# A four-layer cross-attention chain on one core: narrow-layer query projections issued one half slot earlier

## The chip, the cores and the metric

The kernel runs on one core of one Trainium2 chip. The metric is the device time of one execution in microseconds. The kernel before was run twice beside its profiled execution.

## The reference

Four cross-attention layers work in sequence on one activation x of 8 batches x 128 tokens x 128 channels. All four attend to the same context of 8 x 128 keys x 256 channels. Layers 0 and 3 are the narrow ones (16 heads of 8 channels, 4 key/value heads, RMS norm of the input in front); layers 1 and 2 are the wide ones (16 heads of 64 channels, no norm, a bias on four key columns).

```python
# layers 0 and 3 (narrow)
xn = rmsnorm(x, norm_w)                       # inv = rsqrt(mean(x*x) + 1e-5)
q = (xn @ wq).reshape(B, T, 16, 8)
k, v = cond @ wk, cond @ wv                   # 4 heads of 8
attn = softmax(q k^T / sqrt(8))
x = x + (attn v) @ wo
# layers 1 and 2 (wide)
q, k, v = x @ Wq, ctx @ Wk, ctx @ Wv          # 16 heads of 64
attn = softmax(q k^T / 8 + col_bias)
x = (attn v) @ Wo + bo + x
```

## The kernel before

**Jobs and halves.** One job is one layer of one batch; there are 32. `ROWS` and `JOBS` put them in this order: jobs 0 to 3 are layer 0 of batches 0 to 3, jobs 4 to 11 are layers 1 and 2 of these batches, jobs 12 to 15 layer 3. Jobs 16 to 31 are the same for batches 4 to 7: 16 to 19 layer 0, 20 to 27 wide, 28 to 31 layer 3. So the narrow jobs are 0 to 3, 12 to 19 and 28 to 31. Each job has two halves of 8 heads: half o is half h of job n, with o = 2n + h. An even o is a job's first half, an odd o its second. Every engine has its own program, written out by hand, that runs `half` for o = 0 to 67, and the engines meet by semaphores alone. In what follows "half 31" on an engine is the piece of its program for o = 31.

**TensorE, half o** (`half` in the tensor block). First come the scores of o into two PSUM banks (`scores`, L785 for narrow jobs, L798 for wide ones), then the weighted values of o - 3 (`weighted_values`; for a narrow job only once, in the even half, L832), the transposes of the probabilities of o - 2 (L811), the projections of the context that the table `FILLS` puts into this half (keys and values for later jobs, L673 to L675), the query projection of the next job (`queries`), and in even halves the output projection of job n - 2 (L861). For a narrow next job `queries` does its work in the even half only: qn = wn * x (L757), and beside it, into two further columns of the same bank, the mean of the squares of x (L758). It waits for `q_read` (the one bank q_ps has been read) and for `sq_ready` (the squares are made).

**VectorE, half o.** In odd halves the residual of job n - 2 comes first (L618 or L620). Then four maxima per side of the scores (`scores_out`, L592; a custom instruction that also copies the scores to SBUF), with the reciprocals of the row sums of half o - 1, side 1, between the two sides (`inverse_sums`, L599). After them `outputs_out` (the weighted values, to SBUF), and, in an odd half in front of a narrow job, `narrow_queries`: the mean square (L571), the queries rounded (qn_hi, L573) and what rounding left of them (qn_lo, L575). Then the transposed probabilities of o - 2 go to SBUF (L603) and the reciprocals of half o, side 0, are made.

**ScalarE, half o.** Exponentials, four per side (L468), the copies of projections out of PSUM, and for narrow jobs one side of the transposed probabilities (L485).

**GpSimd, half o.** `normalise` for side 0 and side 1 (L361), each waiting for its reciprocals; those of side 1 are made by VectorE in its half o + 1. Behind them stand, in this order, the smaller things for narrow jobs: the values of job n (`narrow_values`, L337) in half 2n, `inverse_root` (L343) of job m in half 2m - 2, `square` (L355) of job m in half 2m - 4, and the keys spread over the heads (`diagonal_keys`, L313). Each engine takes its instructions strictly as they are written:

```python
if o == 2 * n - 2 and n > 0:
    inverse_root(n)
if o == 2 * n - 4 and n >= 2:
    square(n)
```

**What narrow scores wait for.** `scores` of a narrow job waits for its spread keys, for `qn_lo_made` (VectorE has split the queries) and for both banks of the half before to have been read.

Of the kernel before, what the change touches and what calls it, by code (L numbers as in the profile page):

```python
# [49 lines left out]
NARROW = (0, 3)  # L50
# [18 lines left out]
NJOBS = len(JOBS)  # L69
NARROW_JOBS = [n for n, (l, b) in enumerate(JOBS) if l in NARROW]  # L70
# [35 lines left out]
def job(n):  # L106

    return JOBS[n] if 0 <= n < NJOBS else (None, None)


def is_narrow(n):

    return 0 <= n < NJOBS and JOBS[n][0] in NARROW


def is_wide(n):

    return 0 <= n < NJOBS and JOBS[n][0] not in NARROW


def uses(n, h):

    return sum(2 if is_wide(m) else 1 for m in range(n)) + (h + 1 if is_wide(n) else 1)


def narrow_index(n):

    return NARROW_JOBS.index(n)


def build(nc, xT, ctxT, narrow_w, narrow_kv, kv_w, qo_w, small, tokens, outT):
    with ExitStack() as ctx:
# [109 lines left out]
        def valid(o):  # L242

            return 0 <= o < 2 * NJOBS

        def scalar_copy(o):

            return valid(o) and is_narrow(o // 2)
# [167 lines left out]
        def _(act):  # L416
# [39 lines left out]
            def wide_queries(n, h):  # L456
                if n == 4:
                    act.wait_ge(bias_made, 1)
                act.wait_ge(q_full, uses(n, h))
                nc.scalar.activation(qT[:, 4 * h:4 * h + 4, :], q_ps[:].rearrange("p (c t) -> p c t", c=4),  # L460
                                     ACT.Copy, scale=-WIDE_D ** -0.5).then_inc(q_read, 1)
# [49 lines left out]
        def _(dve):  # L511
# [41 lines left out]
            def split_piece(i):  # L553

                dve.wait_ge(piece_hi, i + 1)
                nc.vector.tensor_tensor(w_lo[:, i], piece_in[i], w_hi[:, i].bitcast(F32),  # L556
                                        ALU.subtract).then_inc(piece_lo[0 if i < 4 else 2], 1)
# [9 lines left out]
            def narrow_queries(n):  # L567

                use = narrow_index(n) + 1
                dve.wait_ge(q_full, uses(n, 0))  # L570
                nc.vector.tensor_scalar(rms[:, n % 2:n % 2 + 1], ms_ps[:, 0:1], EPS, None, ALU.add  # L571
                                        ).then_inc(rms_out, 1)
                nc.vector.tensor_scalar(qn_hi[:, n % 2], qn_ps, -NARROW_SCALE, None, ALU.mult).then_inc(qn_hi_made, 1)  # L573
                dve.wait_ge(qn_hi_made, use)
                nc.vector.scalar_tensor_tensor(  # L575
                    out=qn_lo[:, n % 2], in0=qn_ps, scalar=-NARROW_SCALE, in1=qn_hi[:, n % 2].bitcast(F32),
                    op0=ALU.mult, op1=ALU.subtract).then_inc(qn_lo_made, 1)
                dve.wait_ge(qn_lo_made, use)
                dve.sem_inc(q_read, 1)

            def scores_out(o, side):

                n, h = o // 2, o % 2
                l, b = job(n)
                bias = no_bias[:].broadcast_to([P, S]) if l in NARROW else col_bias[:, l - 1, :]
                scale = inv_rms[:, n % 2:n % 2 + 1] if l in NARROW else 1.0
                if l in NARROW and h == 0 and side == 0:
                    dve.wait_ge(rms_made, narrow_index(n) + 1)
                dve.wait_ge(scores_full[side], o + 1)
                for q in range(4):  # L590
                    cols = slice(q * S, (q + 1) * S)
                    last = nc.vector.tensor_tensor_reduce(  # L592
                        out=probs[:, o % PROBS_RING, side, cols], in0=scores_ps[side][:, cols], in1=bias, scale=scale,
                        scalar=HUGE, op0=ALU.add, op1=ALU.min, accum_out=negmax[:, o % 2, side, q:q + 1])
                last.then_inc(scores_read[side], 1)

            def inverse_sums(o, side):
                dve.wait_ge(exps_made[side], o + 1)
                nc.vector.reciprocal(inv[:, o % 2, side, :], rowsum[:, o % 2, side, :]).then_inc(inv_made[side], 1)  # L599

            def transposes_out(o, side):
                dve.wait_ge(pt_full[side], o + 1)
                nc.vector.tensor_copy(probsT[:, o % 2, side, :], pt_ps[side][:]).then_inc(pt_read[side], 1)  # L603

            def outputs_out(n, h):
                dve.wait_ge(v_full, uses(n, h))
                if is_narrow(n):
                    nc.vector.tensor_copy(oT[:, 0, :], v_ps[:, 0:T]).then_inc(v_read, 1)
                else:
                    nc.vector.tensor_copy(oT[:, 4 * h:4 * h + 4, :], v_ps[:].rearrange("p (c q) -> p c q", c=4)  # L610
                                          ).then_inc(v_read, 1)

            def add_input(n):

                l, b = job(n)
                dve.wait_ge(y_full, n + 1)
                if l in NARROW:
                    ins = nc.vector.tensor_tensor(x[:, b, :], y_ps, x[:, b, :], ALU.add)  # L618
                else:
                    ins = nc.vector.scalar_tensor_tensor(out=x[:, b, :], in0=y_ps, scalar=vec[:, l + 1:l + 2],  # L620
                                                         in1=x[:, b, :], op0=ALU.add, op1=ALU.add)
                ins.then_inc(y_read, 1)

            def half(n, h):
                o = 2 * n + h
                if h == 1 and n >= 2:
                    add_input(n - 2)
                if valid(o):
                    scores_out(o, 0)
                if valid(o - 1):  # L630
                    inverse_sums(o - 1, 1)
                if valid(o):
                    scores_out(o, 1)
                if valid(o - 3) and (h == 0 or is_wide(n - 1)):
                    outputs_out((o - 3) // 2, (o - 3) % 2)
                if h == 1 and is_narrow(n + 1):
                    narrow_queries(n + 1)
                if valid(o - 2):
                    transposes_out(o - 2, 0)
                    if not scalar_copy(o - 2):  # L640
                        transposes_out(o - 2, 1)
                if o == 0:
                    split_piece(0)
                if valid(o):
                    inverse_sums(o, 0)
                if o in (0, 1, 2):
                    split_piece(o + 1)
                if o == 3:
                    match_tokens()
                if o == 5:  # L650
                    column_bias()
                if o in (6, 7):
                    split_piece(o)
# [11 lines left out]
            for n, h in HALVES:  # L665
                half(n, h)

        @block.tensor
        def _(pe):
# [77 lines left out]
            def queries(n, h):  # L747

                l, b = job(n)
                if l in NARROW and h == 1:  # L750
                    return
                if n > 0:
                    pe.wait_ge(q_read, uses(n, h) - 1)
                if l in NARROW:
                    pe.wait_ge(sq_ready, narrow_index(n) + 1)
                    first = NQ + NARROW.index(l) * C
                    nc.tensor.matmul(qn_ps, wn[:, first:first + C], x[:, b, :], start=True, stop=True)  # L757
                    nc.tensor.matmul(ms_ps, x_sq[:, n % 2, :], mean_w[:, 0:2], start=True, stop=True  # L758
                                     ).then_inc(q_full, 1)
                    return  # L760
                pe.wait_ge(qo_loaded[l - 1], 16)
                pe.wait_ge(y_read, JOBS.index((l - 1, b)) + 1)
                for c in range(4):
                    first = WQ + (4 * h + c) * P
                    last = nc.tensor.matmul(q_ps[:, c * T:(c + 1) * T], w_qo[:, l - 1, first:first + P], x[:, b, :],  # L765
                                            start=True, stop=True)
                last.then_inc(q_full, 1)
# [97 lines left out]
            def half(n, h):  # L865
                o = 2 * n + h
                if valid(o):
                    scores(n, h)
                if valid(o - 3):
                    weighted_values((o - 3) // 2, (o - 3) % 2)  # L870
                if valid(o - 2):
                    transpose_probs(o - 2)
                for name in FILLS.get(o, []):
                    project_context(name)
                if n + 1 < NJOBS:
                    queries(n + 1, h)
                if h == 0 and n >= 2:
                    output_projection(n - 2)
# [66 lines left out]
```

## Time and profile before

| what | us |
|---|---|
| two timed runs | 385.28 and 386.11 |
| their median | 385.69 |
| the profiled execution | 386.43 |
| span of the profiled execution, first to last instruction | 384.6 |
| mean granted TensorE clock | 0.978 of full speed |

The profile names engines PE (TensorE), PEld (its weight loads), DVE (VectorE), ACT (ScalarE), POOL (GpSimd) and SP. A row of the timeline gives start, length, engine, line, tiles, shapes and a count of merged instructions, and in brackets the idle time of the engine before it with what ended it. A row of the busy times by stretch gives the stretch, its length, and for PE, PEld, DVE, ACT and POOL the busy time with the number of instructions, then the granted clock of TensorE, the share of the DMA engines and GB/s. All starts are microseconds from the first instruction.

### The profile page before, as it was taken

The page shows a single profiled execution, that of the slowest core. Times are in us where ns is not written, and L with a number is a line of the kernel's source. Part 1 is how long each engine was busy: PE and PEld are TensorE (multiplying, and loading weights), DVE is VectorE, ACT ScalarE, POOL GpSimd, SP SyncE. Part 2 cuts the span into 40 slices and gives each one's busy share as a digit, 9 for nine tenths or more (in the row PEclk, how much of TensorE's full clock was granted, in tenths as well). Part 3 has the DMA queues.
Part 4 walks back from the last instruction along what each step waited for, and adds up shares of the span by engine and source line. Part 5 has one row for each costly group of instructions (what it writes and reads, how often), then busy time and mean ns, then how long its engine had stood idle before and what let it go on. Part 6 is the DMA issues. An engine that isn't in the chain of part 4 may idle for free.

```text
span 384.6 us, 10544 instructions
## 1 busy us (share of the span) xinstructions
PE 364.7 (95%) x3554; PEld 317.6 (83%) x3554; DVE 255.2 (66%) x1401; ACT 280.2 (73%) x1176; POOL 205.9 (54%) x236
## 2 busy tenths in 40 slices
PE   8899999999999999999999999999999999997866
PEld 7787798899999998888878878888999998776645
DVE  2999875547447465875766666667464785887672
ACT  4698998757558556756988889897566866666692
POOL 4898944623324236665776765443333436667661
PEclk9799999999999999999999999999999999999698
DMA  8923000000000000000000000000000000000000
GB/s 254 401 75 162 1 5 0 2 3 3 2 0 3 2 2 1 3 2 0 9 9 9 7 3 3 2 3 2 2 1 2 3 2 3 0 3 3 7 9 14
DMA packets 4739, 9.71 MB, mean 25 GB/s; under 512 B 592, under 2 KB 3152, under 8 KB 4432
## 3 DMA queue, kind: packets, MB, share of 16 engines
q1 hardware_dynamic: 4400, 8.72, 6.3%
q8 instruction: 29, 0.48, 0.5%
q10 hardware_dynamic: 288, 0.33, 0.3%
q14 instruction: 22, 0.18, 0.2%
HBM read 8.53 MB, written 0.52 MB: 24 GB/s over the span
## 4 chain that ended last, share of the span: by engine, by line
PE 80%; DVE 14%; ACT 3%; issue 1%; POOL 1%; DVEq 0%; POOLq 0%
PE pt_ps L811 13%; PE scores_ps L798 9%; DVE probs L592 9%; PE v_ps L861 9%; PE q_ps L765 7%; PE fill_ps L673 7%; PE fill_ps L674 7%; PE fill_ps L675 7%; PE v_ps L843 7%; PE scores_ps L785 6%; PE v_ps L832 4%; ACT probs L468 2%; PE v_ps L883 1%; DVE oT L610 1%; DVE qn_lo L575 1%
## 5 line engine op out<-in xcount | busy, mean ns | idle before, releaser
L468 ACT ACTIVATE probs<-probs,negmax 128x128 f32<-128x128 f32 x512 | 198.6, 391 | 82.9 <-DVE negmax L592 82.7
L361 POOL TENSOR_TENSOR probs<-probs,inv 128x512 f32<-128x512 f32 x128 | 136.5, 1069 | 163.2 <-DVE inv L599 162.8
L468 ACT ACTIVATION_READ_ACCUMULATOR probs<-probs,negmax 128x1 f32 x512 | 96.9, 189 | 0.0
L592 DVE CUSTOM_DVE_ANT_0 probs<-scores_ps,col_bias 128x128 f32<-128x128 f32 x256 | 58.2, 283 | 41.0 <-PE scores_ps L798 41.0
L592 DVE CUSTOM_DVE_ANT_0 probs<-scores_ps,no_bias,inv_rms 128x128 f32<-128x128 f32 x256 | 73.5, 342 | 13.3 <-PE scores_ps L785 12.8
L811 PE MATMUL pt_ps<-smalls,probs 128*128 128x128 f32 x512 | 72.0, 285 | 0.0
L811 PEld LDWEIGHTS pt_ps<-smalls,probs 128*128 128x128 f32 x512 | 56.8, 144 | 14.2 <-issue 12.7
L603 DVE COPY probsT<-pt_ps 128x512 f32<-128x512 f32 x96 | 62.9, 682 | 3.5 <-PE pt_ps L811 1.5
L592 DVE DVE_READ_ACCUMULATOR2_ANT negmax<- 128x1 f32 x512 | 42.0, 82 | 0.0
L673 PE MATMUL fill_ps<-c_hi,w_hi 128*128 128x256 f32 x128 | 38.4, 300 | 0.2 <-DVE w_lo L556 0.2
L798 PE MATMUL scores_ps<-kT,qT 64*128 64x128 f32 x512 | 37.2, 285 | 0.0
L674 PE MATMUL fill_ps<-c_hi,w_lo 128*128 128x256 f32 x128 | 36.3, 284 | 0.0
L675 PE MATMUL fill_ps<-c_lo,w_hi 128*128 128x256 f32 x128 | 36.3, 283 | 0.0
L843 PE MATMUL v_ps<-probsT,v 128*64 128x128 f32 x512 | 35.0, 279 | 1.2 <-DVE probsT L603 0.6
L798 PEld LDWEIGHTS scores_ps<-kT,qT 64*128 64x128 f32 x512 | 31.1, 187 | 3.9
L765 PE MATMUL q_ps<-x,w_qo 128*128 128x128 f32 x256 | 33.8, 275 | 0.0
L843 PEld LDWEIGHTS v_ps<-probsT,v 128*64 128x64 f32 x512 | 27.4, 136 | 6.6 <-issue 3.5
L765 PEld LDWEIGHTS q_ps<-x,w_qo 128*128 128x128 f32 x256 | 31.8, 191 | 0.8
L861 PE MATMUL v_ps<-oT,w_qo 128*128 128x128 f32 x256 | 31.7, 277 | 0.7 <-DVE oT L610 0.5
L861 PEld LDWEIGHTS v_ps<-oT,w_qo 128*128 128x128 f32 x256 | 29.9, 192 | 0.9 <-DVE oT L610 0.9
L620 DVE SCALAR_TENSOR_TENSOR x<-v_ps,smalls,x 128x128 f32<-128x128 f32 x16 | 5.6, 350 | 37.1 <-PE v_ps L861 37.1
L673 PE MATMUL fill_ps<-w_hi,c_hi 128*128 128x512 f32 x64 | 27.4, 429 | 0.1
(94 smaller groups left out, 596.2 us busy)
## 6 DMA issues: line engine op xcount, KB each, us to landing
kT<-in_kv_w SPq DMA_DIRECT2D x6, 512.0 KB, 4.9
w_qo<-in_qo_w SPq DMA_DIRECT2D x2, 1024.0 KB, 8.8
v<-in_ctxT SPq DMA_DIRECT2D x4, 256.0 KB, 9.6
v<-in_kv_w SPq DMA_DIRECT2D x2, 512.0 KB, 11.8
outT<-x SPq DMA_DIRECT2D x8, 64.0 KB, 1.6
x<-in_xT SPq DMA_DIRECT2D x1, 384.0 KB, 8.8
oT<-in_narrow_kv ACTq DMA_DIRECT2D x1, 320.0 KB, 3.1
wn<-in_narrow_w SPq DMA_DIRECT2D x2, 128.0 KB, 5.2
```

The costliest lines, as they stand in the source:

```text
L361: nc.gpsimd.tensor_tensor(p4, p4, inv[:, o % 2, side, :].unsqueeze(2).broadcast_to([P, 4, S]), ALU.mult,).then_inc(probs_made[side], 1)
L468: last = nc.scalar.activation(e, e, ACT.Exp, scale=-1.0, bias=negmax[:, o % 2, side, q:q + 1], accum_out=rowsum[:, o % 2, side, q:q + 1])
L592: last = nc.vector.tensor_tensor_reduce(out=probs[:, o % PROBS_RING, side, cols], in0=scores_ps[side][:, cols], in1=bias, scale=scale, sca ...
L603: nc.vector.tensor_copy(probsT[:, o % 2, side, :], pt_ps[side][:]).then_inc(pt_read[side], 1)
L673: nc.tensor.matmul(out, a_hi, b_hi, start=(n == 0), stop=False)
L674: nc.tensor.matmul(out, a_lo, b_hi, start=False, stop=False)
L675: last = nc.tensor.matmul(out, a_hi, b_lo, start=False, stop=(n == len(moving) - 1))
L765: last = nc.tensor.matmul(q_ps[:, c * T:(c + 1) * T], w_qo[:, l - 1, first:first + P], x[:, b, :], start=True, stop=True)
L798: last = nc.tensor.matmul(scores_ps[side][:, c * S:(c + 1) * S], qT[rows, 4 * h + c, :], kT[rows, f % KV_RING, 4 * h + c, b % 2 * S:(b % 2 ...
L811: last = nc.tensor.transpose(pt_ps[side][:, cols], probs[:, o % PROBS_RING, side, cols], identity)
L843: last = nc.tensor.matmul(v_ps[side * WIDE_D:(side + 1) * WIDE_D, c * T:(c + 1) * T], v[:, f % KV_RING, b % 2, head * WIDE_D:(head + 1) * ...
L861: last = nc.tensor.matmul(y_ps, w, oT[:, c, :], start=(c == 0), stop=(c == (1 if l in NARROW else IC) - 1))
```

## The change

`queries` of a narrow job m moves on TensorE from the end of half 2m - 2 to the end of half 2m - 3 where job m - 1 is narrow too. `narrow_queries` of the same job moves on VectorE from half 2m - 1 to half 2m - 2. That concerns 12 jobs: 2, 3, 13 to 19, 29, 30 and 31. Jobs 1, 12 and 28 stay where they were, and so do the wide ones. GpSimd, ScalarE and SyncE have the same programs as before.

```diff
+def query_half(n):
+
+    return 2 * n - 3 if n >= 2 and is_narrow(n - 1) else 2 * n - 2
...
# VectorE, half(n, h)
                     outputs_out((o - 3) // 2, (o - 3) % 2)
-                if h == 1 and is_narrow(n + 1):
-                    narrow_queries(n + 1)
+                for m in NARROW_JOBS:
+                    if m > 0 and query_half(m) == o - 1:
+                        narrow_queries(m)
...
# TensorE, queries(n, h)
                 l, b = job(n)
-                if l in NARROW and h == 1:
-                    return
...
# TensorE, half(n, h)
                 for name in FILLS.get(o, []):
                     project_context(name)
-                if n + 1 < NJOBS:
+                for m in NARROW_JOBS:
+                    if m > 0 and query_half(m) == o:
+                        queries(m, 0)
+                if is_wide(n + 1):
                     queries(n + 1, h)
```

Five lines are added in front, so L785 of before is L789 of after, L757 is L761, L861 is L865, and on VectorE each line is 5 further down.

**TensorE, end of half 31 and start of half 32, before.** Scores_ps are the score banks, kd_hi and kd_lo the spread keys of job 16, qn_hi and qn_lo its queries; the rows of fill_ps are the end of the projection that `FILLS` puts into half 31.

```order
L673 MATMUL fill_ps<-w_hi,c_hi 128x512
L674 MATMUL fill_ps<-w_hi,c_lo 128x512
L675 MATMUL fill_ps<-w_lo,c_hi 128x512
L785 MATMUL scores_ps<-kd_hi,qn_hi 128x512 [waits kd_made,qn_lo_made,scores_read_1,scores_read_0]
L785 MATMUL scores_ps<-kd_hi,qn_hi 128x512
```

The same place after:

```order
L679 MATMUL fill_ps<-w_hi,c_hi 128x512
L680 MATMUL fill_ps<-w_hi,c_lo 128x512
L681 MATMUL fill_ps<-w_lo,c_hi 128x512
L761 MATMUL q_ps<-x,wn 128x128 [waits sq_ready,q_read]
L762 MATMUL q_ps<-mean_w,x_sq 128x2
L789 MATMUL scores_ps<-kd_hi,qn_hi 128x512 [waits kd_made,qn_lo_made,scores_read_1,scores_read_0]
L789 MATMUL scores_ps<-kd_hi,qn_hi 128x512
```

The query projection of job 17, with its wait for the squares, now stands between the projections of half 31 and the scores of half 32. It stood behind the projections of half 32.

**TensorE, end of half 32, before.**

```order
L675 MATMUL fill_ps<-c_lo,w_hi 128x256
L757 MATMUL q_ps<-x,wn 128x128 [waits sq_ready,q_read]
L758 MATMUL q_ps<-mean_w,x_sq 128x2
L861 MATMUL v_ps<-oT,wn 128x128 [waits v_read]
L785 MATMUL scores_ps<-kd_hi,qn_hi 128x512 [waits kd_made,qn_lo_made,scores_read_1,scores_read_0]
```

And after, where the output projection follows the context projection at once:

```order
L679 MATMUL fill_ps<-c_hi,w_hi 128x256
L680 MATMUL fill_ps<-c_hi,w_lo 128x256
L681 MATMUL fill_ps<-c_lo,w_hi 128x256
L865 MATMUL v_ps<-oT,wn 128x128 [waits v_read]
L789 MATMUL scores_ps<-kd_hi,qn_hi 128x512 [waits kd_made,qn_lo_made,scores_read_1,scores_read_0]
```

**VectorE, end of half 31, before.** Negmax are the maxima, q_ps the bank of the projected queries, pt_ps the transposed probabilities.

```order
L592 ISA negmax 128x1
L571 TENSOR_SCALAR rms<-q_ps 128x1 [waits q_full]
L573 TENSOR_SCALAR qn_hi<-q_ps 128x128
L575 SCALAR_TENSOR_TENSOR qn_lo<-q_ps,qn_hi 128x128 [waits qn_hi_made]
L603 COPY probsT<-pt_ps 128x512 [waits qn_lo_made,pt_full_0]
L599 RECIPROCAL inv<-rowsum 128x4 [waits exps_made_0]
```

The end of an even half there, after:

```order
L597 ISA negmax 128x1
L613 COPY oT<-v_ps 128x128 [waits v_full]
L576 TENSOR_SCALAR rms<-q_ps 128x1 [waits q_full]
L578 TENSOR_SCALAR qn_hi<-q_ps 128x128
L580 SCALAR_TENSOR_TENSOR qn_lo<-q_ps,qn_hi 128x128 [waits qn_hi_made]
L608 COPY probsT<-pt_ps 128x512 [waits qn_lo_made,pt_full_0]
```

The three instructions of the query split have left the odd half and stand in the even half before it, behind the copy of the weighted values.

## Rows read from the trace of the kernel before

**Rows 1.** TensorE's wait for the split queries, whole span: total, times, longest.
```profile
PE scores_ps L785 <- DVE qn_lo L575: 7.8, 8, 2.1
```

**Rows 2.** Busy time by stretch: a wide stage, and the narrow halves 27 to 38.
```profile
48.00:176.00 128.00, 127.82 (x1282) 115.35 (x1281) 78.03 (x431) 89.28 (x376) 57.35 (x62) 1.00 0.01 2
176.00:238.00 62.00, 58.67 (x564) 48.52 (x564) 43.05 (x258) 50.88 (x219) 42.66 (x55) 1.00 0.02 6
```

**Rows 3.** Timeline, TensorE, end of half 30 to start of half 32.
```profile
196.54 0.38 PE L757 MATMUL q_ps<-x,wn 128*128 128x128 f32 x2
...
196.90 0.47 PE L861 MATMUL v_ps<-oT,wn 128*128 128x128 f32 x2
197.29 0.50 PE L785 MATMUL scores_ps<-kd_hi,qn_hi 32*128 32x512 f32 x2
...
199.82 0.40 PE L673 MATMUL fill_ps<-w_hi,c_hi 128*128 128x512 f32 x1
201.36 0.49 PE L785 MATMUL scores_ps<-kd_hi,qn_hi 32*128 32x512 f32 x2 [0.68 <-DVE qn_lo L575]
```

**Rows 4.** Timeline, VectorE, half 31.
```profile
198.29 0.35 DVE L592 CUSTOM_DVE_ANT_0 probs<-scores_ps,no_bias,inv_rms 128x128 f32<-128x128 f32 x1 [0.60 <-PE scores_ps L785]
...
199.38 0.17 DVE L599 RECIPROCAL inv<-rowsum 128x4 f32<-128x4 f32 x1
...
200.54 0.15 DVE L571 TENSOR_SCALAR rms<-q_ps 128x1 f32<-128x1 f32 x1
...
200.92 0.29 DVE L575 SCALAR_TENSOR_TENSOR qn_lo<-q_ps,qn_hi 128x128 fp32r<-128x128 f32 x1
```

**Rows 5.** Timeline, GpSimd, end of half 30.
```profile
199.63 1.04 POOL L361 TENSOR_TENSOR probs<-probs,inv 128x512 f32<-128x512 f32 x1 [2.16 <-DVE inv L599]
200.62 0.29 POOL L337 COPY v_narrow<-vn 128x128 f32<-128x128 f32 x1
200.87 0.55 POOL L343 TENSOR_TENSOR inv_rms<-rms,half_power 128x1 f32<-128x1 f32 x1
201.38 0.40 POOL L355 TENSOR_TENSOR x_sq<-x 128x128 f32<-128x128 f32 x1
```

**Rows 6.** Timeline, TensorE, start of half 30, behind a long context projection.
```profile
190.90 0.50 PE L785 MATMUL scores_ps<-kd_hi,qn_hi 32*128 32x512 f32 x2
```

**Rows 7.** The squares, line L355, all 16: shortest, median and longest in ns.
```profile
L355 POOL TENSOR_TENSOR x_sq<-x x16: 395/400/975, 5.3 to 355.4; 128x128 f32<-128x128 f32 x16
```

**Rows 8.** Timelines of GpSimd and TensorE, halves 1 to 4.
```profile
19.78 0.40 POOL L355 TENSOR_TENSOR x_sq<-x 128x128 f32<-128x128 f32 x1
...
22.51 1.04 POOL L361 TENSOR_TENSOR probs<-probs,inv 128x512 f32<-128x512 f32 x1 [0.35 <-DVE inv L599]
...
30.41 0.40 POOL L355 TENSOR_TENSOR x_sq<-x 128x128 f32<-128x128 f32 x1
...
19.83 0.72 PE L785 MATMUL scores_ps<-kd_hi,qn_hi 32*128 32x512 f32 x2
...
29.88 0.50 PE L785 MATMUL scores_ps<-kd_hi,qn_hi 32*128 32x512 f32 x2
```

**Rows 9.** Timelines of GpSimd and TensorE, halves 55 to 62.
```profile
334.14 0.40 POOL L355 TENSOR_TENSOR x_sq<-x 128x128 f32<-128x128 f32 x1
...
355.44 0.40 POOL L355 TENSOR_TENSOR x_sq<-x 128x128 f32<-128x128 f32 x1
...
334.39 0.50 PE L785 MATMUL scores_ps<-kd_hi,qn_hi 32*128 32x512 f32 x2
...
355.42 0.80 PE L785 MATMUL scores_ps<-kd_hi,qn_hi 32*128 32x512 f32 x2 [2.08 <-DVE qn_lo L575]
...
365.96 0.49 PE L785 MATMUL scores_ps<-kd_hi,qn_hi 32*128 32x512 f32 x2 [2.07 <-DVE qn_lo L575]
```

**Rows 10.** Busy time and granted clock in two short stretches near the end.
```profile
354.00:355.00 1.00, 0.00 (x0) 0.00 (x0) 0.96 (x9) 1.00 (x6) 1.00 (x3) 0.92 0.00 0
...
364.00:366.00 2.00, 0.04 (x2) 0.07 (x2) 1.82 (x15) 1.90 (x9) 1.76 (x3) 1.00 0.00 0
```

## The prediction

> **What bounds the kernel now.** I read the busy times by stretch first, then the waits, then the timeline of TensorE, VectorE and GpSimd beside each other in the narrow stages. In the wide stage TensorE is busy 127.8 of 128.0 us, so what is late when that stage begins stays late: nothing absorbs it. In the narrow halves 27 to 38 it is busy 58.7 of 62.0 us, so 3.3 us are idle [rows 2]. The view of waits names the cause: the scores of a narrow job wait for qn_lo, the split queries, 7.8 us in 8 places [rows 1]. Five of these lie in halves 27 to 38, about 0.66 us each, the rest in the last 40 us, two of them 2.1 us long (not all of that is the split's doing, see below).
>
> One such place is half 31. Its scores begin at 197.29; TensorE's last projection there ends about 200.7 (the row at 199.82 and two more of its kind). VectorE reads the first scores at 198.29, 1.00 after they began, and is through with eight maxima at 200.54. Then come L571, L573 and L575, which end at 201.21, and the scores of half 32 begin at 201.36 [rows 3, 4]. So the split costs 0.67 us plus a semaphore hop behind the maxima, and the half lasts 4.07 us where TensorE has work for 3.4. That is what the change removes. In half 29 the projections are longer and the scores of half 30 begin at 190.90 with no wait [rows 6].
>
> **The change part by part.**
> *The query projection costs the same.* Its two matmul groups take 0.36 us (196.54 to 196.90, start of L757 to start of L861) [rows 3]. Each of 12 even halves loses 0.36 us of TensorE's work, each odd half before it gains 0.36. For the sum that is nothing, as long as both halves are bound by TensorE.
>
> *The split leaves the path.* In an odd half VectorE is through 0.67 us sooner. In the even half the split stands behind the maxima and the copy of the weighted values; the transposed probabilities and a reciprocal come 0.67 us later there. VectorE is busy 43.1 of 62.0 us in this stage [rows 2], and the even half is TensorE's; I cost this at nothing. Should VectorE's end of the even half become late, its price would be up to 0.67 us in each.
>
> *The projection now stands behind GpSimd.* `queries` waits for sq_ready before both of its groups, and the squares of job m are the last thing in a row of GpSimd work that runs during TensorE's half 2m - 3. In half 31 the row is: reciprocals of side 1 by VectorE at 199.38 (they stand between the two sides of the maxima of half 31), normalise from 199.63 for 1.04, the values 0.29, the inverse root 0.55, and the squares from 201.38 for 0.40, so to 201.78 [rows 4, 5]. No link of it is moved by the change: the inverse root waits for rms, and in row 200.87 it did not wait. The squares are there 4.49 us after the half began, and TensorE wants them after 3.4 us. In the order of after it must wait, and the scores of half 32, which stand behind the projection, wait with it. Before, the projection came a half later, and the squares had been there for 5 us.
> The scores of half 32 would begin at 201.78 + 0.05 (semaphore) + 0.10 (a cold start of the weight load; both are estimates from the 0.14 between qn_lo's end at 201.21 and the scores at 201.36) + 0.36 = 202.3, in place of 201.36: +0.9. In half 29 it is the same, with 190.90 + 0.9. The pattern (squares about 4.49 us after the scores) stands in the timeline for halves 27, 29, 31, 33 and 35 alike.
> Bounds for this term: if the squares were ready in time, a half with the wait would lose 0.3 instead (0.66 - 0.36), and half 29 would gain 0.36. If GpSimd's row started later because the half before it grew denser, at most one normalise, 1.04, would come on top. I take +0.9, as the row has it.
>
> *A rule against this.* The longest of the 16 squares took 975 ns, against a median of 400 [rows 7]. The Trainium skill, SBUF — State Buffer, "Who interferes with whom", says that VectorE and GpSimd share one pair of SBUF ports under an exclusive lock, which a VectorE instruction with two SBUF inputs can hold, so that a GpSimd instruction waits for all of it. By the rule the row of half 31 stays as it is, since the split reads PSUM (and the row at 200.87, beside the split, is no longer than its like); only at the program's start, where VectorE has SBUF work, could the squares of job 3 take 975 instead of 400 ns. By the row the sum is as below, by the rule 0.6 us more.
>
> *Sum of the middle (halves 23 to 38).* Halves 23 and 25 are long, TensorE-bound wide or mixed halves: the squares are in time, +0.36 each, +0.7. Halves 27, 29, 31, 33, 35: 5 x 0.9 = +4.5. Even halves 24 to 36: 7 x -0.36 = -2.5. Half 37 has no projection any more (job 20 is wide) and loses its wait: -0.6. Together +2.1.
>
> *Sum of the front.* Squares of job 2 end at 20.18 while the scores of half 2 began at 19.83 [rows 8]: now 20.18 + 0.5 + something for the slower clock there, +0.9; half 2 gives 0.36 back. The squares of job 3 end at 30.81, the scores of half 4 began at 29.88. GpSimd's row before them hangs on reciprocals of half 2 (22.51) [rows 8], which move by between 0 and 0.9; I take 0.5, because VectorE was late there by itself. So the scores of half 4 come at 30.81 + 0.5 + 0.5 = 31.8, +1.9, and half 4 gives 0.36 back: +1.5, which the wide stage keeps. Bounds: +1.0 and +2.6.
>
> *Sum of the end.* The squares of job 29 end at 334.54, and the scores of half 56 began at 334.39 [rows 9]: up to +0.65, of which VectorE's own lateness hides some, +0.45. In half 57 VectorE loses the split but the squares of job 30 come last in its place: 0, between -0.4 and +0.4. In half 59 the squares end at 355.84 and the scores had begun at 355.42: with the projection at half clock +1.15; half 60 loses it again, -0.7. Half 61 has no projection and loses the split: -0.66 of the wait of 2.07 [rows 9]; the other 1.4 are VectorE's maxima, which stay. Together +0.25, between -0.7 and +1.0.
>
> Total: 2.1 + 1.5 + 0.25 = +3.9 us. The profiled execution took 386.43 (span 384.6 and 1.8 around it), so its like after would take 390.3. It lies 0.7 above the median of the timed runs, 385.69, so I forecast 389.6: slower by 1.0%, within the 2% that a measurement of this kernel can tell from no change.
>
> **The rivals.**
> *A: the waits go and nothing takes their place.* If the squares were in time for the projection, the change would do what it says. Five waits of 0.66 in the middle fall away, in the end about 0.66 in each of halves 57, 59 and 61, nothing in front: -3.3 - 2.0 = -5.3, 380.4. For it speaks rows 1: the waits exist. Against it stands the end of the squares at 201.78 beside TensorE's 200.7, in a row of GpSimd work that no part of the diff touches [rows 3, 5]. 12%.
> *B: only the front or the end behaves otherwise.* The front is crowded with work that is done once, and there my reading of what VectorE was late for is the weakest. Without the front's +1.5 the time is 388.1. 10%.
> *C: the clock of TensorE falls in the new gaps (the slower side).* TensorE stood still from about 353.3 to 355.42, and its granted clock fell from 2.4 to 1.2 GHz in between (the row 354 to 355 has 0.92); it stood still as long before 365.96 and the clock stayed at 1.00 [rows 9, 10]. The new gaps are about 1.1 us each (200.7 to 201.8) in five odd halves, 1.1 at the end of half 3, 2.6 in half 59. The price: at the lower clock a first pass of scores takes 0.80 against 0.50 [rows 9], and a whole half of 3.3 us of work some 2.6 us more. It decides the sign beyond 2% from two falls on: 3 falls give 389.6 + 7.8 = 397.4. Against it: in rows 2 the clock is 1.00 with gaps of 0.66, and a gap of 2.1 did not bring it down once. 8%, half of it above 393.4.
> The Trainium skill, TensorE: Matmul & The Clock Gate, part 1, says that a block in hardware sets this clock by how busy TensorE has lately been; by that rule longer gaps make a fall likelier, and the trace shows one such fall after a long gap.
>
> **How the numbers follow.** My forecast 70%, rival A 12%, B 10%, C 8%. The main case alone spans 388.0 to 391.5 by the bounds of its terms (front 1.0 to 2.6, end -0.7 to 1.0, middle 1.5 to 2.8). For 8 in 10 it has to reach towards A partly done (some squares in time) and one fall of the clock: 386.0 to 394.0. Leaves out most of A and half of C. Faster by over 2% (below 378.0) lies under even A: 0.02. Slower by over 2% (above 393.4): half of C and a bit, 0.06. The rest, 0.92, is within 2%.
>
> **What would show each step.** In the profile of after the wait of scores for qn_lo should be gone or small in halves 27 to 38, and in its place TensorE should wait for the squares (x_sq, L355's line there) before the query projection, about 1.1 us in each of five odd halves; halves 27 to 35 (odd) should last 4.9 to 5.0 us instead of 4.1, even ones 0.36 less. GpSimd's rows from the reciprocals of side 1 to the squares should keep their lengths. The scores of half 4 should begin at 31.5 to 32, those of half 38 at 236 to 237 (before 232.8). I am wrong if TensorE's wait for x_sq is missing or below 0.3 us, if an even half becomes VectorE's, or if the clock falls between 176 and 240.

## The result, and the profile after

The changed kernel takes 395.05 us (median of 11 timed runs) against 385.37 us for the kernel before (10 runs). The ratio is 1.0249 with a 95% interval of 1.0215 to 1.0284: slower by 2.5%, where slower by 1.0%, within 386.0 to 394.0, was forecast. Nine of the runs lie between 393.06 and 396.13; the other two, 401.3 and 402.6 with a mean clock of 0.948 and 0.938, are left out of the ratio. The profiled execution took 393.0 us with a span of 391.2, against 386.43 and 384.6 before: 6.6 us more span.

The view of waits of the changed kernel (engine and line that waited, releaser, us in total, times, longest):

```profile
PEld q_ps L761 <- issue: 12.0, 8, 2.9
PE q_ps L761 <- POOL x_sq L360: 10.3, 10, 2.6
```

The wait for the split queries [rows 1] is gone from this view, and TensorE waits for the squares instead, 10.3 us in 10 places where it was 7.8 in 8. TensorE waits as long in its weight loads, just ahead of the matmuls (the PEld row); the two are one gap, not to be added.

The timeline of the changed kernel, half 31 on GpSimd and TensorE, which answers to [rows 3, 5]. The half begins at 200.56, after 197.29 before:

```profile
202.90 1.04 POOL L366 TENSOR_TENSOR probs<-probs,inv 128x512 f32<-128x512 f32 x1 [2.02 <-DVE inv L604]
203.88 0.29 POOL L342 COPY v_narrow<-vn 128x128 f32<-128x128 f32 x1
204.13 0.55 POOL L348 TENSOR_TENSOR inv_rms<-rms,half_power 128x1 f32<-128x1 f32 x1
204.65 0.40 POOL L360 TENSOR_TENSOR x_sq<-x 128x128 f32<-128x128 f32 x1
...
200.56 0.50 PE L789 MATMUL scores_ps<-kd_hi,qn_hi 32*128 32x512 f32 x2
...
203.09 0.39 PE L679 MATMUL fill_ps<-w_hi,c_hi 128*128 128x512 f32 x1
...
205.19 0.46 PE L761 MATMUL q_ps<-x,wn 128*128 128x128 f32 x2 [1.24 <-POOL x_sq L360]
...
205.70 0.50 PE L789 MATMUL scores_ps<-kd_hi,qn_hi 32*128 32x512 f32 x2
```

The squares end at 205.05, 4.49 us after the half began, to the hundredth what [rows 3, 5] had. TensorE's projections end about 203.95, it stands still for 1.24 us, and the next scores begin 5.14 us after the last ones, where they had come after 4.07. Halves 27, 29, 31, 33 and 35 all last 5.14 or 5.15 us, the even halves 28, 30, 34 and 36 last 0.43 to 0.46 us less than before; half 32 has a fall of the clock, which comes next.

That is not all. The busy times by stretch of the changed kernel (columns as in [rows 2]; the last three are granted clock, DMA share and GB/s):

```profile
50.00:178.00 128.00, 128.00 (x1286) 115.78 (x1285) 78.64 (x434) 88.62 (x373) 56.40 (x62) 1.00 0.01 2
178.00:240.00 62.00, 56.33 (x504) 45.87 (x503) 39.45 (x236) 47.19 (x200) 41.28 (x54) 0.97 0.02 6
28.00:50.00 22.00, 20.73 (x176) 16.62 (x175) 18.41 (x92) 19.12 (x75) 18.25 (x19) 0.92 0.27 97
```

The clock in the middle stage was 1.00 before [rows 2] and is 0.97 now; between 28 and 50 us it is 0.92. Half 32, right behind the gap above, shows it at close range:

```profile
205.00:207.00 2.00, 1.81 (x26) 1.42 (x30) 0.18 (x1) 1.92 (x9) 2.00 (x3) 1.00 0.00 0
207.00:208.00 1.00, 1.00 (x29) 0.62 (x18) 1.00 (x10) 0.00 (x0) 0.04 (x1) 0.67 0.00 0
208.00:210.00 2.00, 2.00 (x11) 2.00 (x10) 1.90 (x13) 1.84 (x9) 1.84 (x2) 0.50 0.04 8
210.00:211.00 1.00, 1.00 (x7) 1.00 (x7) 0.78 (x2) 1.00 (x5) 0.26 (x2) 0.62 0.00 0
```

TensorE is fully busy from 205.19 on, and yet its clock goes from 2.4 to 1.2 GHz between 207 and 208 and comes back before 211. Half 32 lasts 7.54 us; half 34, with the same kinds of work and no fall, 5.97.

Where the span went, as the start of the scores of a half after less the same before (from the timeline of TensorE; a half with a fall is marked):

```
                           before    after   difference
scores of half 4            29.88    32.02     +2.1
half 5 (fall in half 4)     36.39    39.52     +3.1
half 23                    152.68   155.14     +2.5
half 32                    201.36   205.70     +4.3
half 33 (fall in half 32)  207.79   213.24     +5.5
half 39                    239.68   246.03     +6.4
half 55                    329.84   336.19     +6.4
half 63                    370.05   376.48     +6.4
```

### The profile page after: what moved, and what is told of

It is laid out like the page before. It is cut to its first block, busy times and chain, and to the rows that moved or that the text cites. A ratio compares the mean times of both kernels' runs of the same rounds, so it can differ in the third digit from the quotient of the medians.

```text
span 391.2 us, 10544 instructions
## 1 busy us (share of the span) xinstructions
PE 366.9 (94%) x3554; PEld 319.1 (82%) x3554; DVE 256.5 (66%) x1401; ACT 280.8 (72%) x1176; POOL 206.3 (53%) x236
## 4 chain that ended last, share of the span: by engine, by line
PE 70%; DVE 12%; POOL 8%; issue 7%; ACT 2%; DVEq 0%; POOLq 0%
PE pt_ps L815 11%; PE scores_ps L802 9%; PE q_ps L769 7%; DVE probs L597 7%; PE v_ps L865 7%; PE v_ps L847 7%; PE fill_ps L680 6%; PE fill_ps L679 6%; PE fill_ps L681 6%; PE scores_ps L789 5%; POOL probs L366 3%; PE v_ps L836 3%; DVE probsT L608 2%; PE q_ps L761 1%; POOL inv_rms L348 1%
## 5 line engine op out<-in xcount | busy, mean ns | idle before, releaser
L815 PE MATMUL pt_ps<-smalls,probs 128*128 128x128 f32 x512 | 73.0, 287 | 0.0
L865 PE MATMUL v_ps<-oT,w_qo 128*128 128x128 f32 x256 | 31.7, 277 | 2.3 <-DVE oT L615 2.2
L865 PEld LDWEIGHTS v_ps<-oT,w_qo 128*128 128x128 f32 x256 | 29.9, 192 | 3.0 <-DVE oT L615 2.9
```

Of the source, the lines that this page charges most:

```text
L815: last = nc.tensor.transpose(pt_ps[side][:, cols], probs[:, o % PROBS_RING, side, cols], identity)
L865: last = nc.tensor.matmul(y_ps, w, oT[:, c, :], start=(c == 0), stop=(c == (1 if l in NARROW else IC) - 1))
```

## The experiments

Two things could carry the difference: the wait for squares that GpSimd makes last in its row (theory 1), and the falls of the clock, as a consequence of the gaps or as a cause of their own (theory 3 in the expectations). A third thought was that VectorE's even halves had become too full (theory 2). All ratios are to runs of the kernel before on the same chip at the same time.

### The squares between the two normalise

```diff
# GpSimd, half(o); the changed kernel otherwise
                 if valid(o):
                     normalise(o, 0)
+                for n in NARROW_JOBS:
+                    if o == 2 * n - 4 and n >= 2:
+                        square(n)
+                if valid(o):
                     normalise(o, 1)
                 for n in NARROW_JOBS:
                     if o == 2 * n - 2 and n > 0:
                         inverse_root(n)
-                    if o == 2 * n - 4 and n >= 2:
-                        square(n)
```

> The changed kernel with square(m) on GpSimd between the two normalise of half 2m - 4, ahead of what waits for the reciprocals of side 1. Theory 1 (the query projection waits for squares that are last in a row of GpSimd work): TensorE's wait for x_sq, 10.3 us in 10 places in the changed kernel, goes to under 1 us; odd halves 27, 31, 33 and 35 last about 3.75 us (3.4 of work and 0.36 of projection) instead of 5.14; the time falls below that of the kernel before, to about 380 to 382. Theory 2 (it is the query split in VectorE's even halves that makes things late): moving the squares leaves the time above that of before, 387 or more. Theory 3 (the falls of TensorE's clock are a cause of their own, not the gaps' doing): the waits go but the clock stays at two or three falls more than before, time 384 to 388.

Measured: 380.56 us (4 runs), ratio 0.9868 (0.9800 to 0.9936), span 377.0. The timeline of GpSimd and TensorE at half 31 of this kernel, which begins at 195.77:

```profile
195.04 1.04 POOL L366 TENSOR_TENSOR probs<-probs,inv 128x512 f32<-128x512 f32 x1 [0.29 <-DVE inv L606]
196.04 0.40 POOL L360 TENSOR_TENSOR x_sq<-x 128x128 f32<-128x128 f32 x1
198.10 1.04 POOL L366 TENSOR_TENSOR probs<-probs,inv 128x512 f32<-128x512 f32 x1 [1.66 <-DVE inv L606]
...
199.00 0.38 PE L763 MATMUL q_ps<-x,wn 128*128 128x128 f32 x2
199.22 0.28 PE L764 MATMUL q_ps<-mean_w,x_sq 128*128 128x2 f32 x2
199.43 0.50 PE L791 MATMUL scores_ps<-kd_hi,qn_hi 32*128 32x512 f32 x2
```

The squares are done at 196.44, where GpSimd had been idle, and the half lasts 3.66 us: 3.23 up to the projection and 0.43 from there to the next scores. No row of the waits names TensorE and x_sq any more. And no fall of the clock is left in the middle (busy times by stretch of this kernel):

```profile
176.00:234.00 58.00, 57.77 (x564) 48.48 (x563) 42.95 (x255) 50.72 (x219) 43.49 (x56) 1.00 0.02 7
```

One row of GpSimd's program turns the change from 2.5% slower into 1.3% faster. Theory 2 falls: VectorE's even halves are the same here as in the changed kernel. And theory 3, the clock as a cause of its own, falls with it.

The same kernel with more runs, to narrow the interval:

> The kernel with the squares between the two normalise once more, with more rounds, to narrow its interval. Expected: 379.5 to 381.5, a ratio to before of 0.985 to 0.99, no fall of the clock between 20 and 350 us.

Measured: 380.91 us (9 runs), ratio 0.9893 (0.9852 to 0.9934); its profile has no fall between 20 and 350 us. It is the fastest version tried, 1.1 to 1.3% below the kernel before; both intervals lie below 1.

### The same move in the kernel before

> The kernel before with the same move of square(m) on GpSimd and nothing else. In the order of before the squares are there half a slot to a whole slot before TensorE wants them, so all theories expect no change: 384 to 387. If it were faster or slower by more than 1 us, the place of the squares would act by itself and the run above could not be read as a repair of the change.

Measured: 385.77 us (10 runs), ratio 0.9994 (0.9948 to 1.0040). The place of the squares is worth nothing unless something waits for them; the gain above belongs to the two moves together.

### The squares ahead of the inverse root

```diff
# GpSimd, half(o); the changed kernel otherwise
                     normalise(o, 1)
                 for n in NARROW_JOBS:
+                    if o == 2 * n - 4 and n >= 2:
+                        square(n)
+                for n in NARROW_JOBS:
                     if o == 2 * n - 2 and n > 0:
                         inverse_root(n)
-                    if o == 2 * n - 4 and n >= 2:
-                        square(n)
```

> The changed kernel with square(m) ahead of inverse_root on GpSimd but still behind both normalise: the squares come 0.5 us sooner, no more. Theory 1: TensorE's wait in halves 27, 31, 33, 35 shrinks from 1.24 to about 0.7 us, that of half 29 from 0.55 to 0 to 0.1, the halves last about 4.6 us instead of 5.14; over 8 waits some 3.5 to 4 us less of span, and with shorter gaps perhaps fewer falls of the clock, so 389 to 392 against 395. Theory 2 expects no change (394 to 396).

Measured: 384.60 us (10 runs), ratio 0.9971 (0.9924 to 1.0018). The expectation was off in its size: with a loop of their own the squares also pass the values of the other job (0.25 us), so they end 0.76 us sooner (3.73 us after the half began, not 4.49), not 0.5. Its timelines at half 31, which begins at 196.49, GpSimd first:

```profile
198.82 1.04 POOL L366 TENSOR_TENSOR probs<-probs,inv 128x512 f32<-128x512 f32 x1 [2.02 <-DVE inv L605]
199.82 0.40 POOL L360 TENSOR_TENSOR x_sq<-x 128x128 f32<-128x128 f32 x1
...
200.37 0.46 PE L762 MATMUL q_ps<-x,wn 128*128 128x128 f32 x2 [0.49 <-POOL x_sq L360]
```

The half lasts 4.38 instead of 5.14: what the squares come sooner, the half is shorter, which is theory 1 in its plainest form. But the time fell by 2.8% of the kernel before (1.0249 to 0.9971, some 10.7 us), and the ten odd halves that became shorter (1, 3, 27 to 35, 55, 57 and 59, by 0.33 to 0.76 us each against the changed kernel) give 6.4 together. With gaps of 0.49 us its profile shows no fall between 19 and 350 us; what is left of the gain, some 4 us, fits the clock, which this run alone does not show.

### The gap filled with work nobody reads

```diff
# TensorE, queries(n, h); the changed kernel otherwise
+                for _ in range({3: 10, 15: 10, 16: 4, 17: 10, 18: 10, 19: 10, 31: 22}.get(n, 0)):
+                    nc.tensor.matmul(q_ps[:, 2 * T:3 * T], mean_w[:], mean_w[:], start=True, stop=True)
                 if l in NARROW:
                     pe.wait_ge(sq_ready, narrow_index(n) + 1)
```

> The changed kernel with matmuls whose result nobody reads (128x128, into free columns of q_ps) put in front of the wait for the squares, in number to fill the gap and no more: 10 for jobs 3, 15, 17, 18 and 19, 4 for job 16, 22 for job 31. Extra work: none of the output. Theory 1 with the clock as the gaps' doing: the halves keep their 5.1 us, but the clock does not fall in the narrow stages before the last 15 us; the profile's span falls from 391.2 to about 388.5 and the median from 395 to 389 to 390. If the clock falls all the same (theory 3), the time stays at 394 to 396.

Measured: 395.92 us (4 runs), ratio 1.0281 (1.0203 to 1.0360). This run missed its aim: one such matmul takes 0.22 us, twice what I had reckoned, so halves 27, 31, 33 and 35 lasted 5.9 us. What it shows is that with 0.75 us more in each of these halves the time is the same as without, and its profile has no fall between 19 and 373 us. The next run has the right number.

### The gap filled to its size

> The changed kernel with half as many unread matmuls in front of the wait for the squares: 5 for jobs 3, 15, 17, 18 and 19, 2 for job 16, 11 for job 31. In the run before this one each of them took 0.22 us, so 10 overshot the gap of 1.24 and odd halves lasted 5.9 us. Theory 1 with the clock as the gaps' doing: odd halves 27, 31, 33 and 35 last 5.1 to 5.2 us as in the changed kernel, the clock does not fall between 21 us and the last 30 us, the span of the profile is 388 to 389.5 against 391.2, and the timed median 390 to 391 against 395: the difference of some 4 to 5 us is the price of the clock. If the falls are not the gaps' doing, the median stays at 394 to 396.

Measured: 389.86 us (10 runs), ratio 1.0079 (1.0044 to 1.0114). Half 31 and the stage of this kernel:

```profile
202.29 1.27 PE L759 MATMUL q_ps<-mean_w 128*128 128x128 f32 x10
203.62 0.49 PE L763 MATMUL q_ps<-x,wn 128*128 128x128 f32 x2
...
204.15 0.50 PE L791 MATMUL scores_ps<-kd_hi,qn_hi 32*128 32x512 f32 x2
```

```profile
178.00:240.00 62.00, 61.63 (x587) 51.37 (x587) 42.49 (x254) 49.30 (x211) 42.01 (x54) 1.00 0.02 6
```

The halves are as long as in the changed kernel (5.09 against 5.14), the squares are as late, and TensorE has only been kept busy while it waits. The clock stays at 1.00, and 1.7% of the time, 6.6 us, is gone. Nor is this one profile's doing: the mean clock of its ten timed runs is 0.970 to 0.987, that of all fifteen timed runs of the changed kernel 0.974 at most. So, by the ratios, the difference of 2.5% has two parts: 0.8% (3.1 us) is the wait for the squares less what the change gains, 1.7% (6.6 us) is the clock. The split is rough. Each ratio has an interval of about 0.35% to either side; the two profiles differ by 3.5 us of span only (391.2 and 387.7), 3.2 of it the falls in halves 4 and 32; and the kernel before pays for a fall of its own near its end (below). The added matmuls also fill the gaps of halves 3 and 59, so no single gap is priced by this run.

### The split back in the odd halves

The kernel with the squares between the two normalise, and VectorE's part of the change undone:

```diff
# VectorE, half(n, h)
-                for m in NARROW_JOBS:
-                    if m > 0 and query_half(m) == o - 1:
-                        narrow_queries(m)
+                if h == 1 and is_narrow(n + 1):
+                    narrow_queries(n + 1)
```

> The kernel with the squares between the two normalise, with VectorE's query split put back into the odd halves, so that only TensorE's projection is early. The split of job m then frees q_ps only 3.9 us into the half in which TensorE wants to project job m + 1 after 3.4. Theory 1 (the gain of the repaired kernel needs both moves: what counts is what the scores of the next half wait for last): halves 27, 31, 33 and 35 last about 4.5 us instead of 3.7, halves 37 and 61 get their 0.65 us back, and the time is 386 to 388, no better than before. Theory 2 (the early split burdens VectorE's even halves and costs): the time would be equal to or below that of the repaired kernel, 380 or less.

Measured: 389.32 us (10 runs), ratio 1.0053 (1.0012 to 1.0093). Half 31 begins at 198.22 and ends with

```profile
202.25 0.49 PE L762 MATMUL q_ps<-x,wn 128*128 128x128 f32 x2 [0.65 <-DVEq L586]
...
202.79 0.50 PE L790 MATMUL scores_ps<-kd_hi,qn_hi 32*128 32x512 f32 x2
```

TensorE now waits for VectorE's release of q_ps, and the half lasts 4.57 us, where 4.5 was expected. The split must be early for the projection to be early; the median came out 1.3 us above the range given. Its profile has a mean clock of 0.967, with all the falls in the first 22 and the last 30 us. There TensorE stands still for 2.04 us in half 59 and 2.08 before half 62, where the kernel with the early split has 1.09 and 1.38; that these longer gaps bring the falls is not shown.

### The front left alone

`query_half` from m = 13 on, so that jobs 2 and 3 are where they were.

> The changed kernel with jobs 2 and 3 left where they were in the kernel before (query_half from m = 13 on). It prices the front. By the prediction's sum the front is worth 1.5 us; by the profile of after the scores of half 7 are 2.5 us later than before, part of it a fall of the clock at 33.3 us. Expected: the half starts up to half 26 as in the kernel before, and a median 2 to 3 us below that of the changed kernel, 392 to 393. If the front cost nothing by itself, 395.

Measured: 390.46 us (4 runs, 387.81 to 393.96), ratio 1.0101 (0.9973 to 1.0230). Up to half 23 the halves go as in the kernel before: from half 1 to half 23 it takes 138.7 us, before 138.8, the changed kernel 141.5. The interval is too wide to price the front in time; in the profiles it is 2.8 us, 1.6 of it the fall of the clock in half 4, which depends on the execution: the second profile of the changed kernel (next section) has no fall there and takes 139.9. This profile has the same gaps of 1.24 us in the middle and no fall (clock 1.00 from 178 to 240), while its four timed runs took 387.8, 388.1, 392.8 and 394.0 us with mean clocks of 0.982, 0.982, 0.969 and 0.970: whether a gap brings the clock down differs from execution to execution.

### The changed kernel once more

> The changed kernel itself, profiled and timed again beside the repaired one. If the clock's falls in the new gaps are what spreads its time and lifts it above the 389 to 390 that the waits alone give, this profile again shows falls between 30 and 240 us, directly behind a gap of about 1.2 us, but not in the same halves as in the first profile; the halves without a fall keep 5.14 us. Median 393 to 396.

Measured: 393.36 us (4 runs), ratio 1.0237 (1.0185 to 1.0289). The profile has two falls in the middle and none in front. The one in half 28, in the timeline of TensorE and the busy times:

```profile
183.00 0.46 PE L761 MATMUL q_ps<-x,wn 128*128 128x128 f32 x2 [1.23 <-POOL x_sq L360]
...
184.55 1.94 PE L836 MATMUL v_ps<-probsT,v_narrow 128*32 128x128 f32 x32
```

```profile
183.00:184.00 1.00, 1.00 (x8) 0.94 (x10) 0.00 (x0) 1.00 (x6) 1.00 (x2) 1.00 0.00 0
184.00:185.00 1.00, 1.00 (x18) 0.45 (x18) 0.23 (x1) 0.72 (x3) 0.85 (x1) 0.59 0.07 16
185.00:187.00 2.00, 2.00 (x31) 1.55 (x24) 2.00 (x16) 1.02 (x5) 0.89 (x1) 0.50 0.00 0
```

Half 28 lasts 6.11 us here and 4.56 in the first profile of the same kernel; half 32 lasts 5.98 here and 7.54 there. Half 4 is 5.91 against 7.50. So the falls come behind gaps of about 1.2 us, in other halves each time, and each costs 1.55 to 1.6 us. In the three profiles with such gaps unfilled (two of this kernel, one with the front left alone) there are 14 of them in front of half 38, and 4 are followed by a fall. The gap of 2.64 us in half 59 is followed by one in all three.

## Why the prediction was wrong

**Right: what the change removes.** The wait for qn_lo is gone. In half 37, which has no projection any more, the half fell from 4.06 to 3.43 us; -0.6 was forecast.

**Right: the projection waits for GpSimd.** The row of GpSimd work took 4.49 us as read. The forecast was 4.9 to 5.0 us for the odd halves, and they last 5.14. The semaphore and the start of the weight load were sized at 0.15, and 0.14 it was, from the squares' end at 205.05 to the projection at 205.19. The term that was mis-sized is the projection: from its start to the scores at 205.70 it takes 0.51 us behind the wait, not the 0.36 that it took before (0.43 in the repaired kernel, 199.00 to 199.43). In the kernel with the filled gap it takes 0.53 (203.62 to 204.15) though TensorE had been busy, so a cold start does not explain it, and why it is longer is open. So +0.9 was +1.07. The even halves gave back 0.43 to 0.46, not 0.36 (half 26 even 0.69), and this cancels most of it. The squares of job 3 took 390 ns, not 975, so the prediction's rule against the sum added nothing.

**Right: the sums of the middle and the front.** They show best in the kernel with the filled gap, where no fall comes between 21 and 368 us. From half 23 to half 39 it lost 2.0 us against the kernel before (+2.1 forecast); the front was +1.1 at half 23, and +2.4 at half 4 before the three halves behind it gave some back (+1.5 forecast, its bounds 1.0 to 2.6). Its measured ratio of 1.0079 is 3.1 us, where the sum said 3.9.

**Right by luck: the sum of the end.** From half 55 to half 63 the filled kernel takes 0.15 us less than the kernel before (+0.25 forecast). But half by half it is 0.80 longer in half 55 (0.45 forecast), 0.49 in half 57 (0 forecast) and 1.01 in half 59, and 0.52 shorter in half 61. What hides this is half 60: 6.47 us in the profile before, where the clock had fallen at 354.84, and 4.11 here; the kernel before with its squares moved has no fall there and takes 4.07. Without the falls the end costs more than the forecast's upper bound of 1.0, some 1.7 us over halves 55 to 61, and the 3.1 us above would be larger.

**Right: VectorE's even halves at nothing.** The repaired kernel has the same even halves on VectorE, and there TensorE is busy 57.8 of 58.0 us.

**Wrong: rival C as a rival.** The step that failed is "rival C: the clock of TensorE falls in the new gaps", given 8%, with the argument that the clock was 1.00 with gaps of 0.66 and that a gap of 2.1 us did not bring it down once. The clock was not another way in which it could go; it came on top of the main case, because the main case makes the gaps. It should have been a term of the sum. The rows quoted against it (gaps of 0.66 without a fall, and one of two gaps of 2.1 with one) say that gaps between those sizes lie in open ground, and by the prediction's own count seven of 1.1 us or more were about to be made (halves 3, 27, 29, 31, 33, 35 and 59; the one in half 29 came out at 0.55): at a chance of even one in three each, two falls were to be expected. The runs put 6.6 us on it by the ratios and 3.5 between the profiles, where the waits net of the gains cost 3.1. The price of one fall was over-sized for the middle: 2.6 us for a whole half, measured 1.6, since the clock comes back within the half. Near the end of the kernel before, where it stayed down from 354.84 to 361.67, the fall cost 2.4 (half 60, above).

**The bounds.** 394.0 as the upper end took in one fall. The main case with two to four falls of 1.6 us gives 392.8 to 396, which is where nine of the timed runs lie; how many falls each of them had was not seen.

**Rival A** (the squares in time) did not happen by itself, but its price of -5.3 us is what the repaired kernel makes of it: -1.1 to -1.3%, 4.1 to 5.1 us.

## What to carry to other kernels

An operation moved ahead brings all its waits with it: for each semaphore, look up on the other engine what stands in front of the instruction that raises it, since an instruction that needs nothing new can be late merely because it stands last in its row. Where it stands last, moving it into an idle place of its own engine is the other half of the change. And where a change makes TensorE stand still at regular intervals, its clock is a term of the sum, not a mishap beside it.

## What the runs showed of the hardware

The timed runs of the changed kernel sort by their mean clock: 393.1 to 393.7 us at 0.974, 394.9 to 395.7 at 0.965, 396.1 at 0.960. Gaps of 1.24 us on a TensorE that is otherwise busy were enough to bring its clock from 2.4 to 1.2 GHz, now in one half, now in another: in half 4 and 32 in one execution, in 28 and 34 in a second one of the same kernel, and not at all in the middle of a third kernel with the same gaps. Gaps of 0.49 us (the squares ahead of the inverse root) and 0.66 us (the kernel before) brought none in the profiles taken. The falls in halves 4, 28, 32 and 34 come 1.2 to 2.2 us after the gap has ended (the projection at 183.0, the fall at about 184.2; 205.2 and 207.3), while TensorE is already at work again, so the slow instructions are not the ones that waited. That is not so for every fall: in the kernel before, the one at 354.84 comes inside a gap of 2.08 us that ends at 355.42. The Trainium skill, TensorE: Matmul & The Clock Gate, part 1, has the clock follow how busy TensorE has lately been, and the trace agrees: kept busy through the same gap with matmuls that nobody reads, it did not fall in the middle, and the kernel was 1.7% faster for the added work.
